# Another order of the steps in the first layer's attention and experts loop

## The chip, the cores and the metric

The kernel runs on all 8 cores of one Trainium2 chip, as one program with different data on each core. A core has TensorE (PE in the rows; PEld is its weight load), VectorE (DVE), ScalarE (ACT), GpSimd (POOL) and SyncE (SP, which here only issues DMAs). Each engine runs its own list of instructions strictly as written, and waits on semaphores that other engines raise. The metric is the device time in microseconds of the slowest core.

## The reference, cut to what matters

Two layers, each with attention and a mixture of experts, joined as x + s * silu(g). The change is in layer 0:

```python
xn = _layernorm(x)                               # x: 4 x 512 x 128
# attention: 16 heads of 8, a global token ahead, blocks of 64 causal
attn = einsum('bhqd,bhkd->bhqk', q, k) * scale
attn = softmax(where(mask, attn, -inf))
s = (attn @ v) @ proj_w.T + proj_b
# experts: 8 of width 256, the best 2 of the router weighted
gate = minimum(gu[..., :I] , 7);  up = clip(gu[..., I:], -7, 7)
act = (up + 1) * gate * sigmoid(1.702 * gate)
g = sum over the top 2 of  (act @ down_e + b_e) * weight_e
x = x + s * silu(g)
```

Layer 1 (attention with 16 heads of 64, 16 experts) follows on the x that layer 0 leaves.

## The kernel before, in words

Two cores share a batch element; both compute all 512 rows of it in layer 0, and each its own 256 rows in layer 1. Layer 0 is one function, `layer0`, with a list of instructions for each engine. Ahead of its loop stand the layer norm, the projection to q and k (in halves of 16 bits), the router, and the row maxima of the first quad of heads.

The loop has 24 steps, t = 6 to 29, in four quads of six; `place(t)` gives the quad and the place i in it. A quad is also a group of four heads. Two chains run through it.

**Attention.** Step t makes plain scores for the row maxima of the next group: `tensor_maxima` (L449, two heads at a time, three sets of tiles) writes PSUM banks 0 and 1, and VectorE reduces them (`vector_maxima`, L474; the third set L470, then `vector_lone`, L485). The banks are single, so the scores of t + 1 wait for the reduce of t (`max_taken`). At the quad's end `tensor_rows` (L494, L496) subtracts the maxima from q through bank 2; ScalarE copies that to qm (`scalar_rows`, L502). The same step makes transposed scores of the current group, six steps behind (`tensor_transposed`, L514, banks 2 and 3), which need qm; ScalarE takes exp (`scalar_exp`, L527), and the next transposed product needs that exp done. After two exps `tensor_weighted` (L543, PV, bank 4) multiplies by v. After three PVs ScalarE copies the group's output to ot (`scalar_kept`, L553), TensorE turns it back into bank 4 (`tensor_turned`, L558), and VectorE divides by the sums (`vector_normalise`, L564, L566). The first PV of the next group needs bank 4 free (`z_ready`).

**Experts.** An expert has two units (halves of its width), 16 in all. A unit is two parts, gate and up, of three 16-bit matmuls each (`tensor_part`, L113, L114, L116, banks 5 and 6; the last units also 0 and 1). VectorE adds the bias to gate (`vector_gate`, L635), ScalarE takes up (`scalar_up`, L644) and tanh (`scalar_tanh`, L651), VectorE clamps up (`vector_clamp`, L656) and finishes gate (`vector_glu`, L661, a step later), GpSimd multiplies the two (`gpsimd_hidden`, L669; the last unit VectorE, `vector_hidden`, L677). `tensor_down` (L696, bank 7; the last expert bank 3) needs both units, and `vector_accumulate` (L710) adds the weighted result to acc.

Beside these, ScalarE and GpSimd split the experts' weights into high and low halves (`scalar_split` L605 every third step, `gpsimd_split` L609) and those of layer 1 (the function `later`, L1703 and L1712), whose loads SyncE issues in a fixed order as buffers come free. In the second and third steps the router's weights are turned and its bias product made (L263, L268, L273). After the loop: the last turn and normalise, the last down product, z turned (`tensor_turn`, L790), copied (L972), the output projection (L796), and the update of x (L729 to L743).

Places before: units at 0, 1, 3 and 4; `down_at` 4 (first expert of the quad) and 1 of the next quad (second); PV at 1, 3 and 5; the rows product last but one at 5; the turn of the finished group at 0, ahead of the unit. On ScalarE, qm and ot are copied at the end of place 5. Nothing plans the order: it is written out in the loops.

## Time and profile before

| | us |
|---|---|
| median of 3 runs | 238.78 (236.71 to 239.99) |
| the profiled execution | 235.31 |
| span of its slowest core (core 1) | 233.4 |
| spans of the 8 cores | 227.7 to 233.4 |
| PE busy | 191.8 (82%) |
| DVE busy | 177.9 (76%) |
| ACT busy | 139.3 (60%) |
| POOL busy | 110.0 (47%) |
| loop of layer 0 (from 38.97) to the last PV (117.92) | 79 |

The times of rows are microseconds from the start of the span on core 1. Busy time leaves out waiting, register and semaphore instructions. Matmuls overlap, so that a group of them lasts longer than the step from one start to the next. The page's clock line gives TensorE's granted clock in tenths of full speed (2.4 GHz is 9 or more, 1.2 GHz is 5).

### The profile page before, as it was taken

What the parts mean: (1) busy time and instruction counts of PE and PEld (TensorE: products, weight loads), DVE (VectorE), ACT (ScalarE), POOL (GpSimd) and SP (SyncE); (2) the same over time, 40 slices, a digit from 0 to 9 for tenths busy, and PEclk for the clock granted to TensorE, in tenths of its full rate; (3) what the DMA queues carried; (4) which work ended last, traced back from release to release, by engine and by line L of the source; (5) the groups of instructions that cost most, each with busy time, mean ns of one, the idle gap of its engine ahead of it and who ended that gap; (6) DMA issues with size and microseconds to landing.
All of it is one profiled execution on the core that took longest, in us unless ns stands there. A gap on an engine that the chain in (4) does not pass through costs nothing. (4 is left out here: it accounts for less than half of the span.)

```text
span 233.4 us, 4643 instructions; the slowest of 8 cores (227.7 to 233.4 us)
## 1 busy us (share of the span) xinstructions
PE 191.8 (82%) x1695; PEld 111.4 (48%) x1695; DVE 177.9 (76%) x411; ACT 139.3 (60%) x257; POOL 110.0 (47%) x130
## 2 busy tenths in 40 slices
PE   7199985979797798868977587939999999999881
PEld 2025121223562554534554334426777777767681
DVE  0645688557888878868767769996899999999544
ACT  2123343555775776657722046936899999999940
POOL 6470101144627444564420901431687677767950
PEclk9755557577999999999999999976999999999999
DMA  5946991011110201000000900000000000000000
GB/s 121 304 164 93 251 243 47 11 34 48 45 69 22 70 24 45 25 22 27 0 0 12 327 23 0 1 3 0 0 4 3 0 3 0 3 4 1 3 3 22
DMA packets 11590, 12.12 MB, mean 52 GB/s; under 512 B 616, under 2 KB 9624, under 8 KB 11440
## 3 DMA queue, kind: packets, MB, share of 16 engines
q1 hardware_dynamic: 11424, 11.55, 17.6%
q8 instruction: 14, 0.23, 0.4%
q10 hardware_dynamic: 144, 0.28, 0.4%
q14 instruction: 8, 0.07, 0.1%
HBM read 11.66 MB, written 0.17 MB: 51 GB/s over the span
## 5 line engine op out<-in xcount | busy, mean ns | idle before, releaser
L1139 POOL TENSOR_TENSOR a_pl<-a_p,a_ph 128x1024 f16<-128x1024 f32 (+1 forms) x16 | 33.1, 2067 | 22.6 <-ACT a_ph L1132 22.4
L669 POOL TENSOR_TENSOR e_hid<-e_th,e_up 128x512 f32<-128x512 f32 x15 | 19.5, 1301 | 21.4 <-issue 13.7
L527 ACT ACTIVATE a_pt<-bank 128x1024 f32<-128x1024 f32 (+2 forms) x24 | 21.1, 880 | 10.6 <-PE bank L514 10.6
L1124 ACT ACTIVATE a_p<-bank 128x512 f32<-128x512 f32 x32 | 19.1, 596 | 9.8 <-PE bank L1112 8.5
L1712 POOL TENSOR_TENSOR late_l<-w_late,late_h 128x256 f16<-128x256 f32 x16 | 11.4, 711 | 23.4 <-ACT late_h L1703 23.3
L1081 DVE TENSOR_REDUCE a_mx<-bank 128x1 f16<-128x512 f32 x32 | 20.5, 684 | 0.0
L474 DVE TENSOR_REDUCE a_top<-bank 128x2 f16<-128x384 f32 (+2 forms) x24 | 19.1, 824 | 1.6 <-PE bank L449 1.6
L609 POOL TENSOR_TENSOR w_gul<-w_gu,w_guh 128x512 f16<-128x512 f32 x8 | 9.2, 1156 | 17.9 <-ACT w_guh L605 17.9
L1209 POOL TENSOR_TENSOR e_wl<-w_e,e_wh 128x256 f16<-128x256 f32 x16 | 10.8, 674 | 14.1 <-ACT e_wh L1205 14.1
L644 ACT ACTIVATE e_up<-bank,e_upb 128x512 f32<-128x512 f32 x16 | 11.0, 687 | 10.6 <-PE bank L116 10.6
L1111 PE MATMUL bank<-a_q,a_k 128*128 128x256 f16 x64 | 17.1, 282 | 0.1
L1132 ACT ACTIVATE a_ph<-a_p 128x1024 f16<-128x1024 f32 x16 | 16.9, 1055 | 0.4
L1112 PE MATMUL bank<-a_q,a_k 128*128 128x256 f16 x64 | 17.1, 282 | 0.0
L1071 PE MATMUL bank<-a_k,a_q 128*128 128x512 f16 x32 | 11.1, 399 | 6.5 <-DVE a_k L1062 6.2
L696 PEld LDWEIGHTS bank<-w_down,e_hid 128*128 128x128 f32 x128 | 15.5, 192 | 1.0
L635 DVE TENSOR_SCALAR e_gate<-bank,more 128x512 f32<-128x512 f32 x16 | 11.9, 747 | 4.8 <-PE bank L116 4.7
L696 PE MATMUL bank<-w_down,e_hid 128*128 128x128 f32 x128 | 15.6, 275 | 0.0
L113 PE MATMUL bank<-xh,w_guh 128*128 128x512 f16 x32 | 13.5, 423 | 0.8 <-DVE e_gate L635 0.8
L470 DVE TENSOR_REDUCE a_tile<-bank 128x2 f32<-128x1024 f32 x8 | 9.8, 1222 | 5.6 <-PE bank L449 5.6
L449 PE MATMUL bank<-k,q 32*128 32x192 f16 (+3 forms) x64 | 10.8, 378 | 3.7 <-DVE a_tile L470 2.5
L116 PE MATMUL bank<-xl,w_guh 128*128 128x512 f16 x32 | 13.7, 427 | 0.0
L114 PE MATMUL bank<-xh,w_gul 128*128 128x512 f16 x32 | 13.7, 427 | 0.0
(213 smaller groups left out, 592.0 us busy)
## 6 DMA issues: line engine op xcount, KB each, us to landing
han<-rb_scratch SPq DMA_DIRECT2D x3, 1024.0 KB, 12.7
w_gu<-in_gu SPq DMA_DIRECT2D x8, 256.0 KB, 4.8
w_late<-in_late SPq DMA_DIRECT2D x16, 128.0 KB, 2.1
w_e<-in_e SPq DMA_DIRECT2D x4, 512.0 KB, 6.6
w_down<-in_down SPq DMA_DIRECT2D x1, 1024.0 KB, 10.0
more<-in_more SPq DMA_DIRECT2D x1, 553.0 KB, 7.2
first<-in_first ACTq DMA_DIRECT2D x1, 269.5 KB, 5.6
x<-in_x SPq DMA_DIRECT2D x1, 256.0 KB, 6.5
```

The source lines that it names most:

```text
L114: nc.tensor.matmul(out, wl, xh, start=False, stop=False)
L116: return nc.tensor.matmul(out, wh, xl, start=False, stop=True)
L474: ins = nc.vector.reduce_max(top[:, g % 2, i, 64 * pair:64 * pair + 64:32], smax[:, :, at:at + SEEN[i]], AXX)
L527: nc.scalar.activation(pt[:, c % 3, 2 * pair:2 * pair + 2, 0:w], st[:, :, 0:w], ACT.Exp, scale=scale).then_inc(s["exp_done"], 1)
L669: nc.gpsimd.tensor_tensor(hid[:, u % 4, :], th[:, u % 3, :], up[:, u % 3, :], ALU.mult).then_inc(s["hid_done"], 1)
L696: ins = nc.tensor.matmul(out[:, i * C:(i + 1) * C], hid[:, (2 * e + half) % 4, i * P:(i + 1) * P], w["down"][:, e, half, :], start=half == ...
L1081: nc.vector.reduce_max(mx[:, h % 2, i:i + 1], smax[:, i, :], AXX).then_inc(s["max_taken"], 1)
L1111: nc.tensor.matmul(ob, k2[:, h % 3, keys], q2[:, h % 3, :], start=True, stop=False)
L1112: ins = nc.tensor.matmul(ob, k1[:, h % 3, keys], q1[:, h % 3, :], start=False, stop=old < 0)
L1124: nc.scalar.activation(p32[:, h % 2, 2 * u:2 * u + 2, :], st[:, u, :].rearrange("p (c n) -> p c n", c=2), ACT.Exp).then_inc(s["exp_done"], 1)
L1132: nc.scalar.activation(ph[:, h % 2], p32[:, h % 2], ACT.Copy).then_inc(s["hi_ready"], 1)
L1139: nc.gpsimd.tensor_tensor(pl[:, h % 2, some], p32[:, h % 2, some], ph[:, h % 2, some], ALU.subtract).then_inc(s["lo_ready"], 1)
```

## The change

The steps keep their functions; the places at which they are issued are others. On TensorE a step is now: the rows product of the next quad (place 5), the unit, a PV (places 0, 2, 4), the maxima scores of t + 1, the transposed scores of t + 1, a down product, the turn of the quad before (place 1). Units are at places 0, 2, 3 and 5, in the last quad at 0, 1, 2 and 3; down products at 1 and 4, in the last quad at 1, 3 and 5. The last PV and the last turn stand after the loop. VectorE normalises at place 1, multiplies the last hidden unit within the loop, and has the last accumulate and the update's gate ahead of the last normalise. ScalarE copies ot at place 0 of the next quad, and takes the update's tanh ahead of the copy of z. The last down product goes to bank 7 like the others, so its wait for the last exp is gone and one for the accumulate before it is there.

```diff
--- before.py
+++ after.py
@@ -576,8 +576,7 @@
             "z_ready": s["z_ready"], "exp_done": s["exp_done"], "max_taken": s["max_taken"]}
 
 
-def experts0(nc, m, xh, xl, w, gu_split, cw, acc, bank, route, maxima_taken,
-             scores_done):
+def experts0(nc, m, xh, xl, w, gu_split, cw, acc, bank, route, maxima_taken):
 
     first_spare = UNITS0 - 3
 
@@ -590,7 +589,7 @@
 
         return u - 2 if u > first_spare else u - 1
 
-    outs = [bank[:, 7, :]] * (E0 - 1) + [bank[:, 3, :]]
+    outs = [bank[:, 7, :]] * E0
     upb = m.sb("e0_upb", [P, E0, 2])
     gate = m.sb("e0_gate", [P, 3, S])
     th = m.sb("e0_th", [P, 3, S])
@@ -686,10 +685,8 @@
         if e == 0:
             down_loaded(pe)
             pe.wait_ge(route["acc_ready"], 1)
-        elif e < E0 - 1:
+        else:
             pe.wait_ge(s["accumulated"], e)
-        else:
-            scores_done(pe)
         out = outs[e]
         for i in range(NT):
             for half in range(2):
@@ -772,8 +769,7 @@
                         lambda pe: pe.wait_ge(norm["hi_ready"], 1))
         att = attention0(nc, m, k, q4, k4, v0, z0, bank, proj, g["preset"])
         moe = experts0(nc, m, xh, xl, w, loaded["gu_split"], cw, acc, bank, route,
-                       lambda pe: pe.wait_ge(att["max_taken"], STEPS),
-                       lambda pe: pe.wait_ge(att["exp_done"], STEPS))
+                       lambda pe: pe.wait_ge(att["max_taken"], STEPS))
         upd = update(nc, m, "u0", NT, x[:], s[:], acc, lambda eng: eng.wait_ge(g["s_ready"], 1),
                      lambda eng: eng.wait_ge(moe["accumulated"], E0))
         zt, proj_out = bank[:, 0, :], bank[:, 1, :].rearrange("p (t c) -> p t c", c=C)
@@ -804,7 +800,10 @@
         def unit_at(t):
 
             quad, i = place(t)
-            return 4 * quad + (0, 1, None, 2, 3, None)[i] if i % 3 < 2 and quad >= 0 else None
+            if quad < 0:
+                return None
+            slot = ((0, None, 1, 2, None, 3) if quad < NG0 - 1 else (0, 1, 2, 3, None, None))[i]
+            return None if slot is None else 4 * quad + slot
 
         def glu_at(t):
             return unit_at(t - 1) if t > ROUNDS else None
@@ -812,13 +811,20 @@
         def down_at(t):
 
             quad, i = place(t)
-            if i == 4 and quad >= 0:
-                return 2 * quad
-            return 2 * quad - 1 if i == 1 and quad >= 1 else None
+            if i == 1:
+                return 2 * quad - 1 if quad >= 1 else None
+            if quad == NG0 - 1:
+                return {3: E0 - 2, 5: E0 - 1}.get(i)
+            return 2 * quad if i == 4 and quad >= 0 else None
 
         def late_at(t):
 
             return unit_at(t)
+
+        def weighted_at(t):
+
+            quad, i = place(t)
+            return 3 * quad + i // 2 - 1 if i % 2 == 0 and t > ROUNDS else None
 
         def split_at(t):
 
@@ -849,13 +855,12 @@
             pe.wait_ge(route["lg_taken"], 1)
             att["tensor_rows"](pe, 0)
             pe.wait_ge(g["preset"], 4)
+            att["tensor_maxima"](pe, ROUNDS)
+            att["tensor_transposed"](pe, 0)
             for t in steps:
                 quad, i = place(t)
-                if t < STEPS:
-                    att["tensor_maxima"](pe, t)
-                att["tensor_transposed"](pe, t - ROUNDS)
-                if i == 0 and quad >= 1:
-                    att["tensor_turned"](pe, quad - 1)
+                if i == ROUNDS - 1 and quad + 1 < NG0:
+                    att["tensor_rows"](pe, quad + 1)
                 if unit_at(t) is not None:
                     for part in range(2):
                         moe["tensor_part"](pe, unit_at(t), part,
@@ -866,14 +871,18 @@
                 if t == ROUNDS + 2:
                     loaded["rows"](pe)
                     route["tensor_bias"](pe)
+                if weighted_at(t) is not None:
+                    att["tensor_weighted"](pe, weighted_at(t))
+                if t + 1 < STEPS:
+                    att["tensor_maxima"](pe, t + 1)
+                if t + 1 - ROUNDS < STEPS:
+                    att["tensor_transposed"](pe, t + 1 - ROUNDS)
                 if down_at(t) is not None:
                     moe["tensor_down"](pe, down_at(t), loaded["down"])
-                if i == ROUNDS - 1 and quad + 1 < NG0:
-                    att["tensor_rows"](pe, quad + 1)
-                if i % 2 == 1:
-                    att["tensor_weighted"](pe, 3 * quad + i // 2)
+                if i == 1 and quad >= 1:
+                    att["tensor_turned"](pe, quad - 1)
+            att["tensor_weighted"](pe, 3 * NG0 - 1)
             att["tensor_turned"](pe, NG0 - 1)
-            moe["tensor_down"](pe, E0 - 1, loaded["down"])
             tensor_turn(pe)
             tensor_out(pe)
             keep_busy(nc, k["idle"], bank[:, 6, :], BUSY[2])
@@ -915,16 +924,17 @@
                     moe["vector_glu"](dve, glu_at(t))
                 if unit_at(t) is not None:
                     moe["vector_clamp"](dve, unit_at(t))
-                if i == 0 and quad >= 1:
+                if i == 1 and quad >= 1:
                     att["vector_normalise"](dve, quad - 1)
                 if t == ROUNDS + 2:
                     route["vector_acc"](dve)
+                if glu_at(t) == UNITS0 - 1:
+                    moe["vector_hidden"](dve, UNITS0 - 1)
                 if down_at(t - 1) is not None:
                     moe["vector_accumulate"](dve, down_at(t - 1))
-            moe["vector_hidden"](dve, UNITS0 - 1)
-            att["vector_normalise"](dve, NG0 - 1)
             moe["vector_accumulate"](dve, E0 - 1)
             upd["vector_gate"](dve)
+            att["vector_normalise"](dve, NG0 - 1)
             dve.wait_ge(g["out_ready"], 1)
             nc.vector.tensor_tensor(s[:], proj_out, w["proj0_b"].unsqueeze(1).to_broadcast(
                 [P, NT, C]), ALU.add).then_inc(g["s_ready"], 1)
@@ -964,13 +974,14 @@
                     moe["scalar_split"](act, split_at(t), loaded["gu"])
                 if late_at(t) is not None:
                     later["scalar"](act, late_at(t))
-                if i == ROUNDS - 1:
-                    if quad + 1 < NG0:
-                        att["scalar_rows"](act, quad + 1)
-                    att["scalar_kept"](act, quad)
+                if i == ROUNDS - 1 and quad + 1 < NG0:
+                    att["scalar_rows"](act, quad + 1)
+                if i == 0 and quad >= 1:
+                    att["scalar_kept"](act, quad - 1)
+            att["scalar_kept"](act, NG0 - 1)
+            upd["scalar"](act)
             act.wait_ge(g["zt_ready"], 1)
             nc.scalar.activation(zts[:], zt, ACT.Copy).then_inc(g["zts_ready"], 1)
-            upd["scalar"](act)
 
         @block.gpsimd
         def _(pool):
```

## Rows read from the trace of the kernel before

**Rows 1.** Busy time of each engine (the header names the columns) in the two middle quads.
```profile
63.07:82.67 19.60, 16.20 (x155) 8.99 (x144) 16.43 (x34) 13.34 (x22) 9.72 (x11) 1.00 0.18 55
82.67:102.26 19.59, 16.20 (x155) 8.99 (x143) 16.42 (x34) 13.34 (x22) 10.36 (x11) 1.00 0.09 28
```

**Rows 2.** Waits from 63.07 to 82.67: who for whom, us, times, longest.
```profile
DVE a_tile L470 <- PE bank L449: 1.8, 2, 1.0
```

**Rows 3.** In order of time, a quad's end: start, length, engine, line; idle before in brackets.
```profile
81.30 0.39 PE L494 MATMUL bank<-q,moved 128*128 128x512 f16 x1 [1.36 <-DVE a_top L485]
...
81.84 0.90 PE L543 MATMUL bank<-a_pt,v 128*32 128x257 f32 x24
81.95 0.60 ACT L502 ACTIVATE a_qm<-bank 128x512 f16<-128x512 f32 x1 [0.62 <-PE bank L496]
...
82.90 0.38 PE L514 MATMUL bank<-a_qm,k 32*128 32x512 f16 x2
...
83.33 1.02 ACT L527 ACTIVATE a_pt<-bank 128x1024 f32<-128x1024 f32 x1
```

**Rows 4.** In order of time, the end of layer 0.
```profile
121.84 0.60 PE L790 MATMUL bank<-first,z 128*128 128x128 f32 x4
...
126.08 0.69 DVE L743 TENSOR_TENSOR x<-x,u_gated 128x512 f32<-128x512 f32 x1
```

**Rows 5.** In order of time, one unit: its two parts on PE, then its readers.
```profile
64.38 0.38 PE L113 MATMUL bank<-xh,w_guh 128*128 128x512 f16 x1
...
65.03 0.38 PE L113 MATMUL bank<-xh,w_guh 128*128 128x512 f16 x1
...
65.23 0.75 DVE L635 TENSOR_SCALAR e_gate<-bank,more 128x512 f32<-128x512 f32 x1 [0.43 <-PE bank L116]
...
65.88 0.69 ACT L644 ACTIVATE e_up<-bank,e_upb 128x512 f32<-128x512 f32 x1 [1.13 <-PE bank L116]
...
66.47 0.62 ACT L651 ACTIVATE e_th<-e_gate 128x512 f32<-128x512 f32 x1
...
66.99 0.41 ACT L1703 ACTIVATE late_h<-w_late 128x256 f16<-128x256 f32 x1
```

**Rows 6.** In order of time: a down product, a turn and the normalise that reads it.
```profile
77.50 1.95 PE L696 MATMUL bank<-w_down,e_hid 128*128 128x128 f32 x16
...
119.56 0.66 PE L558 MATMUL bank<-first,a_ot 128*128 128x128 f32 x4 [0.75 <-ACT a_ot L553]
...
120.26 0.26 DVE L564 RECIPROCAL a_r<-bank 128x16 f32<-128x16 f32 x1 [0.83 <-PE bank L558]
```

**Rows 7.** VectorE: three in order of time, then the page's group of the other reduces.
```profile
71.15 1.23 DVE L470 TENSOR_REDUCE a_tile<-bank 128x2 f32<-128x1024 f32 x1 [0.96 <-PE bank L449]
...
72.48 0.68 DVE L661 SCALAR_TENSOR_TENSOR e_th<-e_th,e_gate 128x512 f32<-128x512 f32 x1
...
73.09 1.12 DVE L710 SCALAR_TENSOR_TENSOR acc<-bank,cw,acc 128x128 f32<-128x128 f32 x4
...
L474 DVE TENSOR_REDUCE a_top<-bank 128x2 f16<-128x384 f32 (+2 forms) x24 | 19.1, 824 | 1.6 <-PE bank L449 1.6
```

**Rows 8.** Page's clock line (40 slices of 5.8 us), then busy time in four stretches.
```profile
PEclk9755557577999999999999999976999999999999
...
35.80:39.20 3.40, 0.76 (x9) 0.46 (x9) 3.12 (x5) 0.81 (x2) 0.45 (x1) 0.97 0.22 77
...
49.40:52.80 3.40, 1.94 (x24) 1.25 (x21) 2.20 (x4) 1.91 (x4) 0.79 (x1) 0.98 0.13 39
...
52.80:56.20 3.40, 3.40 (x14) 0.73 (x12) 2.70 (x5) 1.79 (x3) 1.59 (x2) 0.52 0.20 68
...
59.60:63.00 3.40, 2.04 (x40) 1.27 (x38) 2.75 (x7) 1.95 (x4) 2.16 (x3) 1.00 0.12 39
```

**Rows 9.** In order of time: the slowest clamp, and the multiply beside it.
```profile
108.10 1.28 POOL L669 TENSOR_TENSOR e_hid<-e_th,e_up 128x512 f32<-128x512 f32 x1 [0.77 <-issue]
108.11 1.56 DVE L656 TENSOR_SCALAR e_up<-e_up 128x512 f32<-128x512 f32 x1
```

## The prediction

> **What bounds the kernel now.** I read the busy shares by stage first, then the waits of one quad, then its instructions in order of time. Layer 0's loop works in quads of six steps, and the two middle quads repeat to the hundredth: 19.6 us each. In one of them VectorE is busy 16.4 us and TensorE 16.2 us at full clock [rows 1]; both have a little over 3 us to lose. The waits say where: VectorE stands 1.8 us before its reduce of the third score tile [rows 2], TensorE 1.36 us before the rows product at the quad's end (the idle time in brackets at 81.30) [rows 3]. Neither engine is the bound alone; it is a hand-over at every step (scores, reduce, next scores) between two engines that are each five sixths full. From the quad's start at 102.26 it takes to 126.8 until x is written (126.08 plus 0.69) [rows 4].
>
> **What the change does, in instructions.** No instruction is added or removed, on any engine or DMA queue; 24 steps are cut differently. Moved: the maxima and transposed products of step t+1 behind the units of step t; PV one step later; units from places 0, 1, 3, 4 of a quad to 0, 2, 3, 5 (last quad 0, 1, 2, 3); down products behind the next scores; the turn of a finished quad and its normalise from place 0 to 1; the rows product ahead of place 5's unit; on ScalarE the copy of qm stays last of place 5 and the copy of o (ot) goes to place 0. So what counts is the order of waits. I walk one quad in the new order.
>
> Lengths, each from a start to the next start of the engine. TensorE: rows product 0.54; one part of a unit 0.65, a unit 1.30, and its reader starts 0.85 after the part starts (65.23 after 64.38) [rows 3, 5]; scores 0.24 to 0.43, their reader 0.43 behind (estimates: no row of theirs is shown, the transposed product's reader stands for it); transposed 0.32, its exp 0.43 behind; PV 0.83 to 1.0 [rows 3]; down 1.9; turn 0.4, its reader 0.70 behind [rows 6]. ScalarE: up 0.59, tanh 0.52, late 0.31, split about 0.55 (estimate, as tanh: the same 512 columns), exp 0.75 to 0.9, qm or ot 0.60 [rows 3, 5]. VectorE: gate 0.65 and clamp 0.34 (0.75 and about 0.43 less an overlap of 0.1), glu 0.61, accumulate 1.03, reduces 1.33 for the third tile and 1.0 to 1.27 for the others (three of mean 0.82 in two steps), normalise 0.5 (estimate, two small operations: 0.26 and about as much again) [rows 5 to 7]. A hop between engines is 0.05.
>
> Zero is the start of the rows product of place 5.
> - TensorE: rows to 0.54, unit to 1.84, scores of the next place 0 to 2.18. The next transposed product waits for qm.
> - ScalarE: in the new order it must first do the up of that unit, ready at 0.54 + 0.65 + 0.85 = 2.04, so up to 2.64, tanh to 3.16, split to 3.71, late to 4.02, then qm, done at 4.62. TensorE goes on at 4.67: **2.5 us idle**. Before, place 5 had no unit; qm started 0.65 after the rows product and the transposed product came 1.6 after it [rows 3]. That is 3.1 later, of which the unit now done (1.3) is given back.
> - VectorE: gate at 1.39 (idle since before zero), clamp 2.78, accumulate to 4.15, reduce of place 0 to 5.42, gate of the place-0 unit at 4.99 + 0.85 = 5.84, glu to 7.11, clamp 7.23 to 7.57, reduce of place 1 at 7.71 (TensorE: unit to 6.29, PV to 7.21, scores), to 8.78, glu to 9.39.
> - TensorE, place 1: scores at 8.87 (they need that reduce), transposed at 9.51 (it needs the exp, which stands behind ot on ScalarE: ot 7.92 to 8.44, exp to 9.46), **down to 11.7, only then the turn**. VectorE's normalise, next in its queue, starts at 12.38: **3.0 us idle**. Before, the turn was ahead of the units and of down, and normalise waited for nothing.
> - From there VectorE has no gap: normalise 12.87, place 2 to 16.23, place 3 to 19.11, place 4 to 20.72, reduce of place 5 to 22.1. TensorE waits 1.15 and 1.2 for reduces there, which costs nothing. It issues down at 20.75, to 22.63, and only then the next rows product.
>
> So the new quad is 22.6 us against 19.6. VectorE's sum is unchanged (16.3) and its idle time goes from about 3.3 to about 6.4: the 1.8 us before the third reduce [rows 2] is won, the waits for gate at the quad's end (2.0), for up (0.7) and for the turn (3.0) are new. **+3.0 for each of the two middle quads, +6.0.**
>
> First quad: until the scores of its second step nothing differs. Then the routing copy on ScalarE comes behind the up and tanh of a unit, so the bias product starts near 51.2, and one PV is ahead of the scores; against that only two units are done by then in both. By the same walk the next rows product is 0.8 later (bounds -1 and +2.3, as part of it runs at low clock). **+0.8.**
>
> Last quad, from its rows product (1.37 before the 102.26 of rows 1, so 100.89 before, with 25.9 us to go): new 4.99 first transposed, 9.5 to 12.1 transposed, down, turn, 16.1 the last unit, 18.3 down of expert 6, 19.5 the last transposed, 20.1 to 22.0 down of expert 7 (it needs accumulate 6), PV to 22.83, ot to 23.6, turn. VectorE has the gate of the update ahead of the last normalise: 24.28 to 24.95, z at 25.5. From the turn of z to the end of x I take the 4.93 us of before (121.84 to 126.77) [rows 4]: 30.5. **+4.6**: down 7 has left the path, but ahead of the last PV it lies on it again.
>
> **TensorE's clock.** From 35.80 to 39.20 TensorE was busy 0.76 us only, and the page's clock line has half clock behind it; from 49.40 to 52.80 it was busy 1.94 us, and 0.52 was granted in the next stretch, to 56.20, on a TensorE that was never idle. From 59.60 to 63.00, with 2.04 us busy, it stayed at 1.00, and so it did at every later quad end with its gap of 1.36 us [rows 3, 8]. The new gap of 2.5 us at each of three quad ends is nearer to the first two. Price of one fall: the unit, the PV and the next scores behind it take twice as long, 1.3 + 0.8 = 2.1 us at most; nothing if the low stretch lands beside VectorE's run of 10 us. Ends 0 and 6.3, I take half: **+3.0**.
>
> **VectorE and GpSimd together.** At 108.1 the clamp took 1.56 us instead of 0.43 while GpSimd multiplied the hidden unit, begun 0.01 us earlier [rows 9]. In the new place 0 the clamp starts 0.05 to 0.1 ahead of that multiply, so I take 0, upper end 1.15 a quad, 3.4 in all. The Trainium skill (SBUF — State Buffer, its part on contention) says that the two share one port pair under an exclusive lock and that the second to issue blocks until the first is done. By that rule each tie lost would cost the rest of a multiply, and the sum would be 3.4 higher with all three lost; the trace agrees with the direction (1.56 against 0.43).
>
> **Sum**: 0.8 + 6.0 + 4.6 + 3.0 = +14.4 us. Layer 1 I leave as it is; its code is the same, only its clock may fall at another place (plus or minus 1). The profiled execution took 235.3 (233.4 span and 1.9 around it), which gives 249.7; the median of three runs is 238.8, 3.5 above the profiled one, which gives 253.2. Forecast 252.5, for the median.
>
> **Rivals.**
> 1. *The walk overprices*: steps slide against each other so that only half of the two stalls is felt (for example the split or late copy is done earlier). For it: TensorE has 6 us of idle in the new quad that could absorb. Against: ScalarE, VectorE work strictly in their queue's order, and both stalls are in the order itself. Half of 11.4 without a clock fall: 244.5; with an off-setting of nearly all, no change.
> 2. *Faster*: the scores issued ahead take away VectorE's 1.8 us wait per quad [rows 2] and, units being spread, up to 0.4 more (estimate, from the rest of its idle time). It decides if the place-5 copy and the turn together cost VectorE under 3.2 us a quad; I count 5.7. If they cost nothing: 2.2 us in each of the four quads less 1 in the last, 7.8 in all, 231. For it: VectorE is only 84% busy. Against: turn behind down is a wait of 1.9 alone.
> 3. *The clock stays down*: before, half clock held once for about 10 us, from 39 to 49 (the digits 7, 5, 7 of the clock line after the 36th us) [rows 8], and not for the 3.4 us that I priced. Twice in the loop that costs 2 x 5 = 10 instead of 3: 260, with lost ties 263.
> 4. *Order changed, nothing moved*: the gains of rows 2 pay for the stalls. 239.
>
> **Chances**: forecast 0.52 (own range 247 to 257), rival 1 0.18, clock 0.12, no change 0.10, faster 0.08. The range that holds 8 in 10: low end in rival 1 at 243, upper end 261 with one long low stretch. A measurement of this kernel tells about 2%, 4.8 us, from no change. Slower by over 2% (above 243.6): 0.52 + 0.12 + most of rival 1 = 0.79; within 2%: 0.13; faster: 0.08.
>
> **What would show it.** In the profile after: quads of 22 to 23 us; in each a TensorE wait of about 2.5 us before the transposed product, for qm; a VectorE wait of about 3 us before the reciprocal of normalise, for the turn; another of 1 to 2 before gate at place 5; VectorE's wait before the third reduce gone; VectorE's busy sum as before; the granted clock below 1.00 after quad ends. Wrong would be quads under 20 us: then the two waits are not on the chain. If quads are right and the whole isn't, the clock or the tail is mis-sized.

## The result: 9.8% slower, 257.3 us

The changed kernel takes 257.33 us (257.22 to 259.13, four runs), beside 237.75 us for the kernel before in the same comparison (235.46 to 239.99, four runs): a ratio of 1.098, with an interval of 1.092 to 1.104. The forecast was 252.5 with a range of 243 to 261, on the median of 238.78 shown before. The direction is right. The rise is 19.6 us between these medians, and 23.4 by the ratio on the 238.78, which makes 262.2 and lies above the range; 14.4 was summed. The profiled execution took 257.29 us, with a span of 255.3 us on the slowest core. In some executions one half of the chip runs slower as a whole; the ratios and intervals leave those out, and of the traces shown only that of c_units is from one.

The page of the kernel after, its head, TensorE's busy time and its clock line (40 slices of 6.4 us; compare [rows 8]):

```profile
span 255.3 us, 4643 instructions; the slowest of 8 cores (248.2 to 255.3 us)
...
PE 203.3 (80%) x1695; PEld 118.5 (46%) x1695; DVE 181.5 (71%) x411; ACT 137.8 (54%) x257; POOL 111.2 (44%) x130
...
PEclk9655577569999797957999587999799999999999
```

Before, the clock line has only nines from the end of the first quad to the end of layer 0. Now it has 7, 7, 5 and 7 among them there, and then 5, 8, 7. Layer 0 is slower and has half clock in it. Layer 1 is as it was: 106.6 us from its first statistics to the end, 106.3 before.

The four quads of the kernel after on its slowest core, each from its rows product to the next, and the fourth to the write of x (length, busy time of PE, PEld, DVE, ACT, POOL, granted clock, DMA share, GB/s; compare [rows 1]):

```profile
38.22:62.42 24.20, 18.72 (x106) 8.16 (x107) 14.95 (x22) 11.21 (x18) 7.06 (x7) 0.72 0.09 28
62.42:85.90 23.48, 17.69 (x146) 10.01 (x143) 17.49 (x33) 13.13 (x22) 10.51 (x10) 0.95 0.16 47
85.90:111.90 26.00, 20.64 (x145) 12.13 (x143) 17.47 (x33) 13.16 (x22) 10.53 (x10) 0.83 0.07 21
111.90:146.84 34.94, 27.60 (x194) 15.50 (x193) 20.44 (x40) 15.51 (x27) 10.36 (x10) 0.84 0.03 8
```

ScalarE's and GpSimd's sums are as before. VectorE has 17.5 us instead of 16.4, of which 0.9 are two operations that came beside one of GpSimd (below). The rest of the time is idle time and slower matmuls. The waits of the quad from 62.42 to 85.90 in the kernel after, VectorE's and TensorE's (who for whom, us, times, longest; compare [rows 2]):

```profile
DVE a_r L564 <- PE bank L558: 2.3, 1, 2.3
DVE e_gate L634 <- PE bank L116: 2.1, 2, 1.7
DVE e_up L655 <- ACT e_up L643: 0.6, 1, 0.6
```

```profile
PE bank L449 <- DVE a_top L474: 2.5, 2, 1.4
PE bank L514 <- ACT a_qm L502: 2.3, 1, 2.3
PE bank L449 <- DVE a_lone L478: 0.9, 1, 0.9
```

VectorE's 1.8 us before the third reduce is gone, as forecast. The predicted waits have come: for the turn's reciprocal (2.3; 3.0 forecast), for gate (1.7; 2.0), for up (0.6; 0.7), and TensorE's for qm (2.3; 2.5). The same quad in order of time, kernel after (start, length, engine, line, operation; idle before it in brackets; compare [rows 3, 6]):

```profile
62.42 0.38 PE L494 MATMUL bank<-q,moved 128*128 128x512 f16 x1
...
63.71 0.75 DVE L634 TENSOR_SCALAR e_gate<-bank,more 128x512 f32<-128x512 f32 x1 [1.70 <-PE bank L116]
...
66.29 0.58 ACT L502 ACTIVATE a_qm<-bank 128x512 f16<-128x512 f32 x1
...
66.93 0.39 PE L514 MATMUL bank<-a_qm,k 32*128 32x512 f16 x2 [2.28 <-ACT a_qm L502]
...
71.09 1.11 DVE L660 SCALAR_TENSOR_TENSOR e_th<-e_th,e_gate 128x512 f32<-128x512 f32 x1
...
71.99 2.05 PE L693 MATMUL bank<-w_down,e_hid 128*128 128x128 f32 x16
...
74.52 0.26 DVE L564 RECIPROCAL a_r<-bank 128x16 f32<-128x16 f32 x1 [2.31 <-PE bank L558]
...
82.34 0.39 PE L449 MATMUL bank<-k,q 32*128 32x512 f16 x2 [1.45 <-DVE a_top L474]
...
82.83 3.27 PE L693 MATMUL bank<-w_down,e_hid 128*128 128x128 f32 x16
...
84.12 0.62 DVE L485 TENSOR_TENSOR a_top<-a_tile,a_lone 128x2 f16<-128x2 f32 x1
...
85.90 0.63 PE L494 MATMUL bank<-q,moved 128*128 128x512 f16 x1
```

Two things are to be seen. The copy of qm starts 3.9 us after its rows product (0.65 in [rows 3]). And TensorE's last two lines are at half clock: the down product that takes 2.05 us at 71.99 takes 3.27 at 82.83, behind a wait of 1.45 us that the prediction had put down as costing nothing.

The means over the eight cores, from the starts of the rows products and of the write of x, say where the time went: first quad +1.6 (24.2 for 22.6), second +5.1 (24.7 for 19.6), third +4.8 (24.4 for 19.6), from the last rows product to the write of x +7.7 (32.9 for 25.2), from there to layer 1's statistics +1.0 (2.0 for 1.0). That is 20.2 of the 20.4 us by which the mean span grew; 0.1 each lies ahead of the first rows product and in layer 1. The slowest core has 1.5 us more in its rise. Half clock falls at other places on each core: from the 56th us to layer 1's statistics there are 14 to 27 us of it, most on cores 3 and 4 (24 and 27); before, 0.1 at most.

### The profile page after: what moved, and what is told of

The parts are those of the page before. It is cut to its first block and busy times, and to the rows that moved or that the text cites. A ratio compares the mean times of both kernels' runs of the same rounds, so it can differ in the third digit from the quotient of the medians.

```text
span 255.3 us, 4643 instructions; the slowest of 8 cores (248.2 to 255.3 us)
## 1 busy us (share of the span) xinstructions
PE 203.3 (80%) x1695; PEld 118.5 (46%) x1695; DVE 181.5 (71%) x411; ACT 137.8 (54%) x257; POOL 111.2 (44%) x130
## 5 line engine op out<-in xcount | busy, mean ns | idle before, releaser
L693 PE MATMUL bank<-w_down,e_hid 128*128 128x128 f32 x128 | 20.1, 321 | 1.8 <-DVE acc L707 1.8
L1092 DVE TENSOR_REDUCE a_mx<-bank 128x1 f16<-128x512 f32 x32 | 20.5, 683 | 0.0
L693 PEld LDWEIGHTS bank<-w_down,e_hid 128*128 128x128 f32 x128 | 18.2, 227 | 2.7 <-issue 2.4
L1723 POOL TENSOR_TENSOR late_l<-w_late,late_h 128x256 f16<-128x256 f32 x16 | 12.4, 777 | 8.4 <-ACT late_h L1714 8.3
L514 PE MATMUL bank<-a_qm,k 32*128 32x512 f16 (+4 forms) x80 | 9.3, 296 | 8.1 <-ACT a_qm L502 7.5
L123 PE MATMUL bank<-idle 128*128 128x512 f16 x40 | 14.1, 515 | 1.6 <-POOL idle L988 1.3
L113 PE MATMUL bank<-xh,w_guh 128*128 128x512 f16 x32 | 14.5, 453 | 0.0
L114 PE MATMUL bank<-xh,w_gul 128*128 128x512 f16 x32 | 14.3, 445 | 0.0
```

The costliest lines, as they stand in the source:

```text
L113: nc.tensor.matmul(out, wh, xh, start=not begun, stop=False)
L114: nc.tensor.matmul(out, wl, xh, start=False, stop=False)
L693: ins = nc.tensor.matmul(out[:, i * C:(i + 1) * C], hid[:, (2 * e + half) % 4, i * P:(i + 1) * P], w["down"][:, e, half, :], start=half == ...
L1092: nc.vector.reduce_max(mx[:, h % 2, i:i + 1], smax[:, i, :], AXX).then_inc(s["max_taken"], 1)
```

## The experiments

They start from the kernel before ("before plus ...") or from the one after ("after, with ..."). TensorE's filler matmuls, where some are added, write into a bank that is free then and compute nothing that is used. A ratio is to the kernel before on the same chip, with its interval. A quad is a middle one, from one rows product to the next.

**Which part costs.** Before plus the scores issued ahead, the rest as it was:

```diff
+            att["tensor_maxima"](pe, ROUNDS); att["tensor_transposed"](pe, 0)
             for t in steps:
-                if t < STEPS: att["tensor_maxima"](pe, t)
-                att["tensor_transposed"](pe, t - ROUNDS)
                 ... turn, units ...
+                (place 5: tensor_rows, tensor_weighted)
+                maxima of t + 1, transposed of t + 1
                 tensor_down
```

> The kernel before with one part of the change alone: maxima and transposed scores of t+1 behind the units of t, and down behind the scores; units, PV, turn, copies and tail where they were. Theory (scores ahead are a gain, and the loss comes from the units' places, the late qm and the late turn): VectorE's 1.8 us wait before the third reduce goes, 18 us a quad, 231 to 234 us. Rival (TensorE blocked behind the reduce of this step is itself the harm, by its idle time and its clock): quads of 20 us or more, 240 to 245 us.

Measured 230.46 us, 0.975 (0.968 to 0.981): 2.5% faster. Its quad, kernel b_look, core 3:

```profile
58.27:77.02 18.75, 16.55 (x143) 8.82 (x144) 17.34 (x34) 13.17 (x22) 10.16 (x10) 1.00 0.18 58
```

The scores ahead are a gain of 0.85 us a quad. On top of it, PV a step later, the copy of o at place 0, turn and normalise at place 1, with the turn ahead of the down product (c_pv) or behind it (c_pvturn):

```diff
+                if i % 2 == 0 and t > ROUNDS: tensor_weighted(3 * quad + i // 2 - 1)
-                if i == 0: tensor_turned(quad - 1)
+                if i == 1: tensor_turned(quad - 1)     # c_pv: here
                 tensor_down
+                if i == 1: tensor_turned(quad - 1)     # c_pvturn: here
```

> The kernel before with its scores ahead, and PV a step later: PV at places 2, 4 and 0 of the next quad, the copy to ot at place 0, the turn and normalise at place 1 with the turn ahead of the down product. Theory: it waits for nothing new of length, quads 18.7 to 19.2, 231 to 233 us. Rival (a later PV holds the exp buffers or the copy holds the next exp): 236 or more.

> As the run with PV a step later, but the turn behind the down product, as the change has it. Theory (normalise, in VectorE's queue, waits for a down product of 1.9 us): 1.3 to 1.9 us more in each of three quads than with the turn ahead, 235 to 238 us. Rival (VectorE has that much idle time anyway): the same as with the turn ahead.

Measured: c_pv 232.24 us, 0.987 (0.978 to 0.997); c_pvturn 236.16, 1.003 (0.996 to 1.009). Their quads, first c_pv on core 4, then c_pvturn on core 5:

```profile
61.16:78.61 17.45, 16.54 (x144) 8.82 (x144) 16.78 (x34) 13.11 (x22) 10.14 (x10) 1.00 0.19 62
```

```profile
63.45:82.64 19.19, 16.60 (x143) 8.85 (x143) 16.77 (x34) 13.11 (x22) 10.15 (x10) 1.00 0.18 57
```

PV a step later takes another 1.3 us off the quad, where no gain was expected (17.45 is 0.67 over VectorE's sum). It is not taken off the whole: c_pv's first quad is 21.3 to 24.1 us, with a granted clock of 0.64 to 0.81 in it, where b_look's is 18.4 to 20.5 us with 0.75 to 0.91. The turn behind the down product costs 1.74 us a quad, near the 1.9 of a down product.

The kernel after, with the units of the first three quads back at places 0, 1, 3, 4:

```diff
-slot = ((0, None, 1, 2, None, 3) if quad < NG0 - 1 else (0, 1, 2, 3, None, None))[i]
+slot = ((0, 1, None, 2, 3, None) if quad < NG0 - 1 else (0, 1, 2, 3, None, None))[i]
```

> The changed kernel with one part undone: units of the first three quads back at places 0, 1, 3 and 4; the last quad as the change has it. Theory (the units' places are the main loss: a place without a unit gives TensorE nothing to do while VectorE reduces, then VectorE nothing while TensorE makes down, PV and the next unit; and place 5's unit delays qm): quads of 19.2 us, as in the run that differs only in the last quad and the tail, 240 to 243 us in all, the rest of the loss being last quad and tail. Rival (turn, PV and the rest of the order lose as much): 248 or more.

Measured 239.07 us, 1.017 (1.012 to 1.023), so 8.1 of the 9.8% are gone with this one line, its waits and its clock together. Kernel a_units, core 6:

```profile
61.80:80.99 19.19, 16.60 (x143) 8.86 (x143) 16.78 (x34) 13.11 (x22) 10.13 (x10) 1.00 0.19 56
```

The quad is c_pvturn's to the hundredth, as expected. From the last rows product to the write of x it takes 28.4 to 28.7 us, c_pvturn 25.2. The new order of the last quad and the tail costs 3.2 to 3.6 us there, with the half clock in it (0.91 to 0.94 granted).

The other way round, only the new places of the units, put into b_look (with the rows product ahead of place 5's unit and the qm copy behind its tanh, as after):

```diff
 (in b_look)
-return 4 * quad + (0, 1, None, 2, 3, None)[i] ...
+slot = ((0, None, 1, 2, None, 3) if quad < NG0 - 1 else (0, 1, None, 2, 3, None))[i]
+                if i == ROUNDS - 1: tensor_rows(quad + 1)      # ahead of the unit
```

> The kernel before with its scores ahead (the 230 us run), and one more part of the change: units at places 0, 2, 3 and 5 in the first three quads, the rows product ahead of place 5's unit, qm behind that unit's up, tanh, split and late. Theory (the late qm is the largest part of the loss): the wait of about 2.3 us before the transposed product is back, quads 21 to 22 us instead of 18.7, 238 to 242 us in all. Rival (place of the units does not matter once VectorE is fed): 231.

Measured 255.77 us, 1.090 (1.080 to 1.101). The expectation is missed by 14 us: units' places alone cost 25 us, more than in company. Its lines are shown for the order of the waits, not for their exact size; core 4, third quad:

```profile
82.07:108.65 26.58, 19.68 (x144) 10.39 (x144) 17.73 (x33) 13.02 (x22) 10.42 (x10) 0.87 0.07 20
```

In that quad, in order of time:

```profile
93.62 0.39 PE L449 MATMUL bank<-k,q 32*128 32x512 f16 x2 [2.31 <-DVE a_lone L478]
...
94.10 3.44 PE L696 MATMUL bank<-w_down,e_hid 128*128 128x128 f32 x16
...
97.47 1.26 PE L543 MATMUL bank<-a_pt,v 128*32 128x512 f32 x8
...
99.53 0.75 DVE L635 TENSOR_SCALAR e_gate<-bank,more 128x512 f32<-128x512 f32 x1 [3.95 <-PE bank L116]
```

This is a place without a unit. TensorE has nothing between its scores and the next scores, which need VectorE's reduce: it waits 2.31 us. Then the down product (at half clock) and PV come ahead of the next unit, and VectorE waits 3.95 us for gate. The two engines take turns where they ran side by side. I had priced only the late qm copy. The same kernel with the qm copy directly behind place 5's exp, to take that part away:

```diff
 att["scalar_exp"](act, t - ROUNDS)
+if i == ROUNDS - 1 and quad + 1 < NG0: att["scalar_rows"](act, quad + 1)
 (up, tanh, split, late)
-if i == ROUNDS - 1 and quad + 1 < NG0: att["scalar_rows"](act, quad + 1)
```

> The kernel before with its scores ahead and units at places 0, 2, 3 and 5 (255.8 us), and qm copied directly behind the exp at place 5. If the late qm is most of what the units' places cost: quads of 20 to 21 us, 238 to 242 us. If it is the places without a unit (1 and 4) where the two engines alternate: quads of 24 us or more, 248 to 253 us.

A single execution: 250.75 us, middle quads of 23.8 to 27.8. Core 5, second quad:

```profile
58.74:83.05 24.31, 17.98 (x144) 10.15 (x143) 17.26 (x33) 13.04 (x22) 10.52 (x10) 0.93 0.15 45
```

The late qm copy is about 5 of the 25 us; the rest are the places without a unit and what the clock does behind them. Here the copy is early and the turn is ahead, and the quad is still 5.6 us longer than b_look's. A granted clock of 0.93 over 24.31 us is 3.4 us at half clock, which can have cost 1.7 at most; so 3.9 us or more are the units' places by order alone (an estimate from these two quads).

**The two predicted waits, repaired in the kernel after.** The qm copy directly behind the exp (a_qm, the same edit as above); the turn ahead of the down product (a_turn); down product and turn ahead of the next scores (a_down):

```diff
 (a_turn)
+if i == 1 and quad >= 1: att["tensor_turned"](pe, quad - 1)
 if down_at(t) is not None: moe["tensor_down"](pe, down_at(t), ...)
-if i == 1 and quad >= 1: att["tensor_turned"](pe, quad - 1)
 (a_down)
+tensor_down, tensor_turned
 if t + 1 < STEPS: att["tensor_maxima"](pe, t + 1)
 ...
-tensor_down, tensor_turned
```

> The changed kernel with one instruction moved: ScalarE's copy of qm at place 5 stands directly behind the exp, ahead of the unit's up, tanh, split and late copies. Order theory (the wait for qm only delays what is behind it): TensorE's 2.3 us wait goes, but VectorE's own queue (accumulate, reduce, gate, glu, clamp) is late next, so a quad gets about 1.1 us shorter, 253 to 254 us in all. Clock theory (the gap of 2.3 us is also what lets TensorE's clock fall at quad ends): stretches of half clock behind the rows product go too, another 1 to 2 us a quad, 248 to 251 us. Rival (the wait for qm is not on the chain at all): 257.

> The changed kernel with the turn of the finished group ahead of the down product at place 1. Order theory: VectorE's wait before the reciprocal (2.3 to 4 us) gets 1.9 us shorter, but the gate and the up result of place 2 are late next, so a quad loses 0.65 us, 255 us in all. If the wait for the turn were the chain's own: 3 x 1.9, 251.5. If off the chain: 257.

> The changed kernel with down and turn ahead of the next scores (places 1 and 4, and in the last quad), units where the change has them. Theory (at places 1 and 4 TensorE idles about 1 and 1.4 us for the reduce because nothing stands ahead of the scores, and then makes VectorE wait): the wait before the reciprocal gets about 1.8 us shorter, quads 1 to 1.5 us shorter at full clock and less half clock, 250 to 253 us. Rival (down ahead of the scores delays VectorE's reduce, the loss the change wanted to avoid): 257 or slower.

Measured: a_qm 255.82 us beside 236.51 before, about 1.08; a_turn 257.1, 1.085 (1.075 to 1.095); a_down 253.5, 1.080 (1.073 to 1.087). The kernel after has 1.098. Three waits of 2.3 us would be 6.9; the repairs give 1.3 to 1.8% each, 3 to 4 us. For a_qm and a_turn that is near what was expected if the next wait in line takes over. In a_qm, core 0, the quad, and then, in order of time, a wait in it that has grown to twice that of the kernel after (0.9 in its waits above):

```profile
61.24:84.23 22.99, 17.96 (x144) 10.23 (x144) 16.79 (x33) 13.13 (x22) 10.81 (x10) 0.93 0.15 48
```

```profile
69.29 0.42 PE L449 MATMUL bank<-k,q 32*128 32x512 f16 x2 [1.84 <-DVE a_lone L478]
```

In a_turn, core 0, VectorE's wait for the turn is shorter, and the next gate is late instead:

```profile
75.12 0.75 DVE L634 TENSOR_SCALAR e_gate<-bank,more 128x512 f32<-128x512 f32 x1 [1.68 <-PE bank L116]
```

In both of these quads there is still half clock (0.93 granted). So what these waits are worth has to be asked with the clock held up.

**The clock.** Filler matmuls in TensorE's waits of the kernel after. a_fill: 9 at place 5 before the product that waits for qm, 4, 4 and 6 at places 1, 3, 4 before the scores that wait for reduces. a_fill2: the same and 7, 3, 5, 3 in the tail.

```diff
+if t + 1 < STEPS and i in (1, 3, 4) and quad >= 1:
+    pe.wait_ge(moe["accumulated"], ...)      # bank 7 is free
+    keep_busy(nc, k["idle"], bank[:, 7, :], {1: 4, 3: 4, 4: 6}[i])
 att["tensor_maxima"](pe, t + 1)
+if i == ROUNDS - 1 and quad + 1 < NG0: keep_busy(nc, k["idle"], bank[:, 3, :], 9)
 att["tensor_transposed"](pe, t + 1 - ROUNDS)
```

> The changed kernel with filler matmuls of 512 columns where TensorE waits: 9 at place 5 ahead of the transposed product, 4, 4 and 6 ahead of the maxima scores at places 1, 3 and 4, from the second quad on. They compute nothing that is used, and no order changes. Clock theory (5 to 8 of the 20 us are TensorE at half clock after its new waits): granted clock in the loop 1.00 after about 60 us, the quads 22.3 us on every core, 250 to 252 us in all. Order-only theory (the whole loss is waits): no gain, 257 or slower by what the fillers are late.

> The run with fillers, with more of them in the tail: 7 ahead of the last down product, 3 ahead of the last turn, 5 ahead of the turn of z and 3 ahead of the output projection; they compute nothing that is used. Clock theory: with fillers up to the third quad's end only, half clock remained from the last down product to the end of layer 0 and into the gap between the layers; it goes, 31.5 us from the last rows product to x written instead of 33.9, and 247 to 249 us in all. Rival (the tail is late by order and by VectorE's slow glu alone): 251.

Measured: a_fill 251.46 us, 1.062 (1.053 to 1.071); a_fill2 249.94, 1.064 (1.056 to 1.072). The quad of a_fill, core 0; then a_fill2's last quad to the write of x, core 0:

```profile
60.27:82.66 22.39, 21.84 (x167) 10.81 (x167) 17.50 (x33) 13.13 (x22) 10.53 (x10) 1.00 0.16 49
```

```profile
107.73:139.48 31.75, 29.42 (x224) 16.38 (x223) 18.93 (x40) 15.53 (x27) 10.48 (x10) 1.00 0.04 12
```

Full clock in both. The third quad is 22.38 to 22.40 us on every core of both kernels, and the second 22.37 to 22.41 wherever no half clock reaches into it (three cores of a_fill and one of a_fill2 have up to 23.4): that is the new order alone, without the clock. More work on TensorE made the kernel faster, by 3.6% of the kernel before in a_fill and 3.4% in a_fill2, about 8 us: that is the clock's share. The tail's fillers are not seen in the ratio, and a_fill2 misses its 247 to 249, but they are seen in the means of the cores: from the last rows product to the write of x 32.5 and then 31.1 us, to layer 1's statistics 2.2 and then 1.0.

Which waits let it fall? Fillers at place 5 alone (a_f5), and at places 1, 3, 4 alone (a_f134):

> The changed kernel with fillers (nothing that is used) at place 5 only, in the wait for qm. If that wait of 2.3 us alone lets the clock fall: granted clock 1.00 in the second and third quad, both 22.4 us on all cores. If the waits of 1 and 1.4 us at places 1, 3 and 4 do it as well: half clock remains there and quads of 23 to 25 us on some cores.

> The changed kernel with fillers at places 1, 3 and 4 only, in the waits for VectorE's reduces. If the wait for qm alone lets the clock fall: half clock and quads of 24 to 26 us as without fillers. If it takes both kinds of wait close together (the 1.4 us of place 4 stands 3.5 us ahead of the 2.3 of place 5, the 0.9 of place 1 4 us behind): full clock, 22.4 us, on most cores.

Measured: a_f5 254.72 us, 1.081 (1.071 to 1.091); a_f134 255.88, 1.086 (1.075 to 1.096). Neither holds the clock. a_f5, core 2, the quad, and then its end in order of time:

```profile
61.54:87.51 25.97, 22.57 (x153) 12.90 (x152) 17.45 (x33) 13.14 (x22) 10.52 (x10) 0.83 0.14 42
```

```profile
83.07 0.61 PE L449 MATMUL bank<-k,q 32*128 32x512 f16 x2 [1.45 <-DVE a_top L474]
...
83.94 3.78 PE L693 MATMUL bank<-w_down,e_hid 128*128 128x128 f32 x16
```

a_f134, core 0, the wait for qm in order of time, and then the busy time of the stretch that holds it and of the stretch behind:

```profile
62.66 0.39 PE L514 MATMUL bank<-a_qm,k 32*128 32x512 f16 x2 [2.29 <-ACT a_qm L502]
```

```profile
61.60:62.80 1.20, 0.14 (x2) 0.09 (x2) 1.20 (x5) 1.01 (x3) 0.90 (x1) 1.00 0.00 0
62.80:66.40 3.60, 3.60 (x16) 1.12 (x18) 2.03 (x3) 1.66 (x3) 1.30 (x3) 0.53 0.34 107
```

In a_f5, core 5, the only half clock of the quad from 62.42 to 86.44 (0.93 granted) comes behind the shortest of its waits for reduces:

```profile
71.24 0.39 PE L449 MATMUL bank<-k,q 32*128 32x512 f16 x2 [0.93 <-DVE a_lone L478]
...
72.00 3.28 PE L693 MATMUL bank<-w_down,e_hid 128*128 128x128 f32 x16
```

Its later waits of 1.02 and 1.45 us bring none. With the qm wait filled, the clock falls behind the waits for reduces; with those filled, it falls behind the qm wait. Neither of my theories (the qm wait alone, or both kinds needed together) holds: either kind alone leaves falls, and to fill one saves only 1 to 2 of the 10%. But no single wait brings a fall each time. a_turn's second quad on core 3 has the qm wait (2.29 us) and two waits for reduces (0.94 and 1.45), all unfilled, and stays at full clock:

```profile
61.88:83.72 21.84, 16.47 (x145) 8.81 (x143) 17.64 (x33) 13.16 (x22) 10.52 (x10) 1.00 0.14 44
```

With all waits filled, the two predicted stalls can be priced, in one execution each: the qm copy directly behind the exp (a_fqm, no filler at place 5), and the turn ahead of the down product (a_fturn):

> The run with all fillers, and qm copied directly behind the exp at place 5 (the fillers there are left out, as the wait is gone). Price of the late qm at full clock: if VectorE's own queue is late next, as I walked it, the quad goes from 22.4 to about 21.3 us; if the wait of 2.3 us is the chain's own, to 20.1.

> The run with all fillers, and the turn ahead of the down product at place 1. Price of the late turn at full clock: if gate and up of place 2 are late next, as I walked it, the quad goes from 22.4 to about 21.7 us; if the wait before the reciprocal is the chain's own, to 20.5.

Their quads, a_fqm and then a_fturn, both on core 0:

```profile
61.58:83.05 21.47, 19.68 (x159) 9.99 (x156) 16.79 (x33) 13.13 (x22) 10.82 (x10) 1.00 0.17 46
```

```profile
60.39:82.27 21.88, 21.54 (x167) 10.85 (x167) 17.67 (x33) 13.15 (x22) 10.54 (x10) 1.00 0.16 51
```

At full clock the late qm copy costs 0.9 us a quad (22.4 less 21.47) and the turn behind down 0.5, close to the 21.3 and 21.7 expected. The waits in the trace are 2.3 us each: most of each is taken up by the next wait in line. The fillers themselves lengthen nothing: a_turn's quad at full clock, without any, is 21.84, and a_fturn's is 21.88. The wholes were 252.8 and 248.05 us. The first is the longer one because the clock still falls on some of its cores: on core 5, with waits of 0.7 and 0.87 us at places 0 and 1, the two quads take 24.98 and 23.95.

**The gains without the losses.** b_look with PV a step later from the second quad on (the first keeps its own places), turn at place 1 ahead of the down product, units as before:

```diff
 (in c_pv)
-if i % 2 == 0 and t > ROUNDS: tensor_weighted(3 * quad + i // 2 - 1)
+if i % 2 == 0 and quad >= 1:  tensor_weighted(3 * quad + i // 2 - 1)
+if quad == 0 and i in (1, 3): tensor_weighted(i // 2)
```

> The kernel before with its scores ahead, PV in the first quad where it was for the first two, and a step later from there, turn ahead of down at place 1. Theory (the first quad of the run with PV later was longer by TensorE's low clock, since it left a place without work): first quad 19 to 21 us as in the run with scores ahead alone, the others 17.45 us, 226 to 229 us in all. Rival (the first quad's length has another cause): 231 to 232.

Measured 227.88 us (227.49 to 228.12), 0.967 (0.960 to 0.973): faster than both kernels. Kernel best1, core 4, first and second quad:

```profile
37.88:56.64 18.76, 16.36 (x111) 7.36 (x112) 15.44 (x25) 13.03 (x22) 7.72 (x8) 0.88 0.12 36
56.64:74.09 17.45, 16.54 (x143) 8.83 (x144) 16.79 (x34) 13.11 (x22) 10.14 (x10) 1.00 0.21 62
```

## Why the prediction held where it did, and where it failed

**The middle quads, order alone: right in size.** Predicted 22.6, 22.4 at full clock (a_fill, a_fill2): +2.8 each instead of +3.0. The steps of the ladder, all at full clock: 19.6 before, 18.75 with the scores ahead, 17.45 with PV later and the turn ahead of down, 19.19 with the turn behind down, 22.4 with the units at 0, 2, 3, 5. The rival "faster" was right that the scores ahead are a gain. Its condition was that the qm copy and the turn together cost under 3.2 us a quad. At full clock they cost 0.9 and 0.5 when taken out one by one, so the condition was met and the kernel was slower all the same: the units' places take 3.2 us a quad back, of which only 0.9 is the copy, and neither the rival nor the walk had the places without a unit as a cost.

**What the 3.0 was put down to: right in part.** The walk named two stalls, the qm copy and the turn. Both are there, and rival 1 (only half of them felt) is nearer to what they cost when taken out one by one: 0.9 and 0.5, 1.4 together if they add, which was not tried. The turn is behind the down product on both sides of the 3.2 us that the units' places cost (19.19 to 22.4), so only the 0.9 of the copy is in it, and 2.3 are left to the places without a unit. c_units shows such a place, and c_unitsqm, an order without the late copy, the late turn and the later PV, gives 3.9 or more for them by estimate; no run has them at full clock by themselves. The walk's own list does not give its 3.0 either: 1.8 won and 2.0, 0.7 and 3.0 new are 3.9.

**The first quad: right in sign.** 0.8 predicted, 1.6 measured, inside its bounds of -1 and +2.3. The same code in a_f134 and a_turn has means of 24.5 and 24.9 us, +1.9 and +2.3. Part of it is the clock (0.67 granted in the mean, 0.73 before), which no run takes out of this quad.

**The clock: the step that failed.** The prediction took +3.0 between 0 and 6.3, since it let the clock fall only behind the 2.5 us wait for qm, and said of TensorE's waits of 1.15 and 1.2 us at places 3 and 4 that they cost nothing. They measure 1.0 and 1.45, and the clock falls behind them too, and behind the 0.93 at place 1. From the means, with a_fill2's lengths taken off: 4.3 us in the two middle quads (24.66 + 24.41 less 2 x 22.4), 1.8 from the last rows product to x (32.9 less 31.1), 1.0 between the layers; in all 7.1, and 8 by the ratios. That is above the upper end of 6.3. The last two pieces were not in the sum at all: it priced the fall where it begins, not the tail in which it lasts. Between the layers the kernel's own filler matmuls lie on the path; kernel after, core 3:

```profile
144.37 4.05 PE L123 MATMUL bank<-idle 128*128 128x512 f16 x9
...
148.72 0.87 DVE L143 BATCH_NORM_STATS2 n_stats<-x 128x6 f32<-128x128 f32 x4 [1.88 <-PEq L750]
```

Nine fillers take 4.05 us, and layer 1's statistics wait 1.88 us for TensorE's sequencer to get past them. In a_fill2, at full clock, that hand-over is 1.0 as before. Rival 3 (the clock stays down, 260) had the better price for the clock, by another way: not a long low stretch twice, but many short ones, all over the loop and the tail.

**The last quad and tail: under-sized.** 4.6 predicted for the order, 5.9 measured at full clock (31.1 in a_fill2 for 25.2). 1.6 of the 5.9 are the late qm copy at its start, as the stretch is 29.5 in a_fqm. Another part is VectorE beside GpSimd, whose cost the prediction took as 0 with an upper end of 3.4. Kernel after, core 3, in the last quad:

```profile
131.47 1.36 POOL L668 TENSOR_TENSOR e_hid<-e_th,e_up 128x512 f32<-128x512 f32 x1 [0.68 <-issue]
131.79 1.59 DVE L660 SCALAR_TENSOR_TENSOR e_th<-e_th,e_gate 128x512 f32<-128x512 f32 x1
...
133.47 0.98 DVE L676 TENSOR_TENSOR e_hid<-e_th,e_up 128x512 f32<-128x512 f32 x1
...
135.64 2.02 PE L693 MATMUL bank<-w_down,e_hid 128*128 128x128 f32 x16 [1.80 <-DVE acc L707]
```

The glu takes 1.59 us beside the multiply, where it took 0.68 without one [rows 7], and the down product behind waits. The Trainium skill (SBUF — State Buffer, Summary: rules for kernel authors) says that where a VectorE instruction has two inputs in SBUF and GpSimd's reads SBUF, the second to issue blocks until the first is done. The trace agrees with this here: issued 0.32 us behind the multiply, the glu ends 0.55 after it. In the middle quads of this core the clamps, for which the prediction feared it, stay at 0.43 (on four others one of them takes 1.06); instead the glu at 71.09 takes 1.11 us and the small combine at 84.12 takes 0.62, where the first took 0.68 and the second, by the trace of before, 0.17: 0.9 of the 1.1 us by which VectorE's sum grew. What of it is on the path is inside the 2.8.

**The spread.** The slowest core sets the time and has 1.5 us more than the mean in its rise. The sum was made for one core. The slowest, core 3, starts its loop late (38.2 for 36.4 in the mean; core 1 before, 38.4) and has 24 us of half clock, where the mean is 19.6.

**Together**: 1.6 + 5.6 + 5.9 for the order (11.4 predicted, 13.1 measured, with the first quad's clock in it), 7.1 for the clock (3.0), 1.5 for the slowest core (0) and 0.2 elsewhere, 21.9 on the span. About 4 of the missing 7.5 us are the clock's.

**What stays open.** What decides whether the clock falls behind a wait. Why c_units (255.8) is as slow as the kernel after, though it has none of the turn's stall: its falls of the clock would have to be filled to tell. What c_pv loses in its first quad is told from its trace and from best1, which keeps that quad as it was and has a ratio of 0.967 beside 0.987, not from a run that changes the clock there alone.

## What to carry to other kernels

Where two in-order engines hand over at every step, work that needs nothing of the other engine (here a unit of an expert) belongs into every gap between a product and the product that waits for its reader; a step without it makes the engines alternate, and an even spread over the steps is not the same as that. A product whose reader has a stage behind it (qm's copy, the turn) goes ahead of independent work in the queue of both engines, and what a wait in the trace is worth shows only when the next wait in line is looked at too. A wait of TensorE of 1 to 2 us that repeats in a loop has to be priced in clock as well as in idle time, and the price falls wherever its half clock lasts, not where the wait is.

## What the runs showed of the hardware that was not expected

TensorE's clock fell to half (1.2 GHz) behind waits as short as 0.93 us in this kernel (a_f5, core 5: the down product behind it takes 3.28 us, where one at full clock takes 2.05), and behind 0.87 in a_fqm, core 5. The kernel before has a wait of 1.36 us in every quad and stays at full clock [rows 1, 3]. Longer waits do not bring a fall each time either. a_down, core 0, has 2.28 us before qm's product and full clock in the quad around it:

```profile
62.10:85.24 23.14, 16.57 (x143) 8.74 (x144) 17.24 (x33) 13.23 (x22) 10.52 (x10) 1.00 0.16 47
```

So neither the longest wait nor the busy time of a quad tells in this kernel where the clock falls: the kernel after has 17.69 us busy in 23.48, more than this one, and falls. And TensorE given more to do, 23 matmuls a quad that compute nothing, made the whole faster by 3.6% of the kernel before (a_fill).
